# Setup and first attention of a two-layer gated cross-attention kernel as one unrolled stage

### What does this kernel compute?

```python
# x (32,100,256), ctx (32,1444,256), mask (32,1444): True = may be used
def xattn0(h, ctx, mask):
    scores = einsum('bsd,bmd->bsm', h, ctx) / sqrt(256)
    scores = where(mask[:, None, :], scores, -1e30)
    out = einsum('bsm,bmd->bsd', softmax(scores, -1), ctx)
    return where(any(mask, -1)[:, None, None], out, 0)

x = x + tanh(g_xattn[0]) * xattn0(layernorm(x), ctx, mask)
x = x + tanh(g_ffn[0]) * moe(layernorm(x))            # 16 experts, 4 for each token, and a shared one
x = x + tanh(g_xattn[1]) * xattn1(layernorm(x), ctx)  # the 54 best scores of a row are kept
x = x + tanh(g_ffn[1]) * ternary_ffn(layernorm(x))
```

### Which lines change?

`setup` and `attention(0, picked=True)` become `attend_picked`, one block with all 32 batches written out. Products are single fp32 ones on plain fp32 operands, so the high and low parts go. Maximum and exponentials read PSUM. Statistics are taken for four batches ahead of the first, and then batch by batch in the loop, before and after a batch's update. The picked biases are written to DRAM by chunk and fetched with four indirect DMAs; the places are turned into one partition by TensorE. There are six context buffers in place of two, and two of each operand and of each PSUM result. The semaphores are those of the expert stage, cleared after this one; three of that stage get semaphores of their own.

```diff
-    places_dram = nc.dram_tensor("places_dram", (B, SLOTS), I32, kind="Internal").ap()
+    chunk_bias_dram = nc.dram_tensor("chunk_bias_dram", (B * MC, P), BF16, kind="Internal").ap()
...
-        def setup():
+        def attend_picked():
...
+            W = SLOTS * P
+                picked_bias, pick_row = sb("picked_bias", [B, W], BF16), sb("pick_row", [B, B * S], BF16)
...
+                CR = [sb(f"CR{n}", [P, SLOTS, D]) for n in range(NCR)]
+                XHAT, XT = [sb(f"XHAT{n}", [P, D]) for n in range(2)], [sb(f"XT{n}", [P, KD, S]) for n in range(2)]
+                T = [sb(f"T{n}", [P, KD, W]) for n in range(2)]
+                PR, PT = [sb(f"PR{n}", [P, W]) for n in range(2)], [sb(f"PT{n}", [P, SLOTS, S]) for n in range(2)]
+                neg, total, inv, factor = sb("neg", [P, B]), sb("total", [P, B]), sb("inv", [P, B]), sb("factor", [P, B])
+                SP, OB, ring = [bank(f"S{n}") for n in range(2)], [bank(f"O{n}") for n in range(2)], [bank(f"ring{n}") for n in range(4)]
...
                 @blk.sync
                 def _(sp):
+                    def load_rows(n):
...
+                    load_rows(1)
+                    sp.wait_ge(bias_ready, 1)
+                    sp.dma_start(chunk_bias_dram.rearrange("(b c) p -> b c p", b=B), chunk_bias[:]).then_inc(bias_out, 16)
+                    sp.wait_ge(placed, 1)
+                    def load_context_parts(b):
+                        rows = [sp.value_load(places[0:1, n * B + b:n * B + b + 1], min_val=0, max_val=B * M - P) for n in range(SLOTS)]
+                        for n, row in enumerate(rows):
+                            sp.dma_start(CR[b % NCR][:, n, :], context_rows[bass.ds(row, P), :]).then_inc(ctx_in[b % NCR], 16)
+                    for b in range(B):
+                        if b >= NCR:
+                            sp.wait_ge(pv_done, b - NCR + 1)
+                        load_context_parts(b)
+                        if b in (1, 3):
+                            load_rows(b // 2 + 2)
...
                 @blk.gpsimd
                 def _(pool):
...
+                    pool.wait_ge(bias_out, 16)
+                    pool.wait_ge(bias_ready, 1)
+                    for n in range(SLOTS):
+                        pool.indirect_dma_start(picked_bias[0:B, n * P:(n + 1) * P], None, chunk_bias_dram,
+                                                bass.IndirectOffsetOnAxis(bias_row[0:B, n:n + 1], 0)).then_inc(biased, 16)
+                    pool.wait_ge(eps_done, 1)
+                    pool.tensor_tensor(RSTD[0:S, 0:4], VEPS[0:S, 0:4], MHALF[0:S, 0:4], ALU.pow).then_inc(rstd_done, 1)
+                    for b in range(4, B):
+                        pool.wait_ge(eps_done, b - 2)
+                        pool.tensor_tensor(RSTD[0:S, b:b + 1], VEPS[0:S, b:b + 1], MHALF[0:S, b:b + 1], ALU.pow).then_inc(rstd_done, 1)
...
+                    def turn_rows(b):
+                        pe.wait_ge(xhat, b + 1)
+                        out_ = take_ring("x", b)
+                        for k in range(KD):
+                            last = pe.transpose(out_[:, k * S:(k + 1) * S], XHAT[b % 2][0:S, k * P:(k + 1) * P], ident[0:S, 0:S])
+                        last.then_inc(ring_full, 1)
+                    def turn_context(b):
+                        pe.wait_ge(ctx_in[b % NCR], 16 * SLOTS * (b // NCR + 1))
+                        for k in range(KD):
+                            out_ = take_ring("k", b, k)
+                            for c in range(SLOTS):
+                                last = pe.transpose(out_[:, c * P:(c + 1) * P], CR[b % NCR][:, c, k * P:(k + 1) * P], ident[:])
+                            last.then_inc(ring_full, 1)
+                    def scores(b):
+                        pe.wait_ge(ring_free, filled("k", b, KD - 1))
+                        if b == 0:
+                            pe.wait_ge(biased, 16 * SLOTS)
+                            pe.wait_ge(consts, 9)
+                        if b >= 2:
+                            pe.wait_ge(probs, b - 1)
+                        for k in range(KD):
+                            pe.matmul(SP[b % 2][0:S, 0:W], XT[b % 2][:, k, :], T[b % 2][:, k, :], start=k == 0, stop=False)
+                        pe.matmul(SP[b % 2][0:S, 0:W], pick_row[:, cols(b, S)], picked_bias[:], start=False, stop=True).then_inc(scores_full, 1)
+                    def turn_probs(b):
+                        pe.wait_ge(probs, b + 1)
+                        out_ = take_ring("p", b)
+                        for c in range(SLOTS):
+                            last = pe.transpose(out_[:, c * S:(c + 1) * S], PR[b % 2][0:S, c * P:(c + 1) * P], ident[0:S, 0:S])
+                        last.then_inc(ring_full, 1)
+                    def weigh(b):
+                        pe.wait_ge(ring_free, filled("p", b))
+                        if b >= 2:
+                            pe.wait_ge(updated, b - 1)
+                        for c in range(SLOTS):
+                            last = pe.matmul(OB[b % 2][0:S, 0:D], PT[b % 2][:, c, :], CR[b % NCR][:, c, :], start=c == 0, stop=c == SLOTS - 1)
+                        last.then_inc(pv_done, 1)
...
+                    for t in range(-2, B):
+                        if 0 <= t + 1 < B:
+                            scores(t + 1)
+                        if t >= 0:
+                            turn_probs(t)
+                        if t + 2 < B:
+                            turn_rows(t + 2)
+                            turn_context(t + 2)
+                        if t == 0:
+                            pe.wait_ge(scalars, 2)
+                        if t >= 0:
+                            weigh(t)
                 @blk.scalar
                 def _(act):
+                    def empty(kind, b, n, out_, width, **how):
+                        act.wait_ge(ring_full, filled(kind, b, n))
+                        act.activation(out_, ring_of(kind, b, n)[:, 0:width].rearrange("p (c s) -> p c s", c=out_.shape[1]), ACT.Copy, **how).then_inc(ring_free, 1)
...
+                    for t in range(-2, B):
+                        if t >= 0:
+                            if t >= 2:
+                                act.wait_ge(pv_done, t - 1)
+                            empty("p", t, 0, PT[t % 2][:], SLOTS * S)
+                        if 0 <= t + 1 < B:
+                            act.wait_ge(neg_max, t + 2)
+                            if t + 1 >= 2:
+                                act.wait_ge(ring_full, filled("p", t - 1))
+                            act.activation(PR[(t + 1) % 2][0:S, :], SP[(t + 1) % 2][0:S, 0:W], ACT.Exp, bias=neg[0:S, t + 1:t + 2],
+                                           accum_out=total[0:S, t + 1:t + 2]).then_inc(probs, 1)
+                        if t + 2 < B:
+                            if t >= 0:
+                                act.wait_ge(scores_full, t + 1)
+                            empty("x", t + 2, 0, XT[t % 2][:], KD * S, scale=float(D) ** -0.5)
+                            for k in range(KD):
+                                empty("k", t + 2, k, T[t % 2][:, k:k + 1, :], W)
                 @blk.vector
                 def _(dve):
...
+                    def normalise(b):
+                        dve.wait_ge(rstd_done, 1 if b < 4 else b - 2)
+                        if b >= 2:
+                            dve.wait_ge(ring_full, filled("x", b - 2))
+                        dve.tensor_scalar(XHAT[b % 2][0:S, :], XN[0:S, b, :], MV[0:S, b, 0:1], RSTD[0:S, b:b + 1], ALU.subtract, ALU.mult).then_inc(xhat, 1)
+                    def greatest(b):
+                        dve.wait_ge(scores_full, b + 1)
+                        dve.tensor_reduce(neg[0:S, b:b + 1], SP[b % 2][0:S, 0:W], AX.X, ALU.max, negate=True).then_inc(neg_max, 1)
+                    def update(b):
+                        dve.wait_ge(pv_done, b + 1)
+                        dve.scalar_tensor_tensor(out=XN[0:S, b, :], in0=OB[b % 2][0:S, 0:D], scalar=factor[0:S, b:b + 1], in1=XN[0:S, b, :],
+                                                 op0=ALU.mult, op1=ALU.add).then_inc(updated, 1)
+                    def measure_out(b):
+                        dve.wait_ge(updated, b + 1)
+                        return linked(dve.bn_stats(stats[0:S, b, :], XN[0:S, b, :]))
...
+                    dve.tensor_reduce(act_c[:, 0:MC - 1], mask_u8[:, 0:(MC - 1) * P].rearrange("b (c p) -> b c p", p=P), AX.X, ALU.max)
+                    follow(dve.tensor_reduce(act_c[:, MC - 1:MC], mask_u8[:, (MC - 1) * P:M], AX.X, ALU.max))
+                    follow(dve.scalar_tensor_tensor(out=key[:], in0=act_c[:], scalar=32.0, in1=iota_c[:], op0=ALU.mult, op1=ALU.add))
+                    follow(dve.max(best[:], key[:]))
+                    follow(dve.tensor_scalar(ge[:], best[:], 32.0, None, ALU.is_ge))
+                    follow(dve.scalar_tensor_tensor(out=ids[:], in0=ge[:], scalar=-32.0, in1=best[:], op0=ALU.mult, op1=ALU.add))
```

(195 more changed lines are left out.)

33 lines of the change are left out of this document (11 added, 22 removed).

### What does the profiler show before the change?

One profiled execution on the slowest core, in us unless ns is written; L12 is line 12 of the kernel. 1 busy time (PEld: TensorE's weight loads), 2 busy tenths in 40 slices (PEclk: granted clock), 3 DMA queues, 4 the chain that ended last, 5 costly groups with the idle time before them and its releaser, 6 DMA issues. The chain is left out here.

```text
span 1652.2 us, 28519 instructions
## 1 busy us (share of the span) xinstructions
PE 1382.6 (84%) x8302; PEld 1142.3 (69%) x8302; DVE 1037.9 (63%) x3323; ACT 737.5 (45%) x1527; POOL 467.0 (28%) x426
## 2 busy tenths in 40 slices
PE   0576776488889699999994799999999999539997
PEld 0455655488888577777773587877778787429997
DVE  9577776454544434423323788988888887483665
ACT  0355554244444244444443455555555555115443
POOL 1333232265464400000005544354444511200000
PEclk9999999699999899999996899999999999759999
DMA  2222221433333335333335233333333320100011
GB/s 83 64 76 76 63 76 51 136 93 101 87 93 103 116 103 179 109 111 109 111 98 171 64 105 133 101 135 116 115 129 102 133 83 32 62 16 1 21 30 30
DMA packets 100944, 149.60 MB, mean 91 GB/s; under 512 B 17274, under 2 KB 88492, under 8 KB 96716
## 3 DMA queue, kind: packets, MB, share of 16 engines
q1 hardware_dynamic: 84428, 120.87, 23.1%
q0 software_dynamic: 16384, 27.11, 5.9%
HBM read 111.05 MB, written 36.83 MB: 89 GB/s over the span
## 5 line engine op out<-in xcount | busy, mean ns | idle before, releaser
L1095 POOL DMA_INDIRECT a1c_GY<-rows_y,POS x128 | 146.3, 1143 | 332.9 <-POOLq L2064 296.1
L1182 PE MATMUL a1c_O<-a1c_PT,a1c_CR 128*128 128x100 f32 x1536 | 198.6, 274 | 0.0
L1182 PEld LDWEIGHTS a1c_O<-a1c_PT,a1c_CR 128*128 128x128 f32 x1536 | 187.9, 194 | 0.9 <-ACT a1c_PT L1225 0.8
L1140 PE MATMUL a1c_S<-a1c_T,a1c_Q 128*100 128x482 f32 (+1 forms) x384 | 163.9, 577 | 1.8 <-ACT a1c_Q L1225 1.0
L2134 PE MATMUL e_GU<-WG,e_XT 128*128 x460 | 156.6, 463 | 0.5 <-issue 0.3
L2218 DVE TENSOR_TENSOR e_HS<-e_HS,e_GU 128x176 f32<-128x176 f32 x115 | 38.9, 338 | 184.4 <-ACT e_HS L2178 184.4
L1225 ACT ACTIVATE a1c_T<-a1c_ring 128x512 f32<-128x512 f32 x192 | 113.7, 599 | 90.7 <-PE a1c_ring L1164 90.0
L1107 POOL TENSOR_SCALAR a1c_sure<-a1c_left,a1c_fin,gains 100x1 f32<-100x1 f32 x32 | 61.1, 1911 | 266.7 <-DVE a1c_fin L1375 266.7
L1651 POOL DMA_INDIRECT rows_x<-m_XROW,POS x96 | 97.8, 1019 | 96.6 <-DVE m_XROW L1957 69.1
L457 POOL TENSOR_TENSOR a0p_NL<-a0p_CR,a0p_NH 128x1024 fp32r<-128x1024 f32 x32 | 75.2, 2350 | 156.1 <-ACT a0p_NH L661 156.1
L1164 PE MATMUL a1c_ring<-ident,a1c_CR 128*128 128x128 f32 x768 | 117.2, 280 | 2.4 <-ACT a1c_XT L1225 1.6
(11 more groups left out here) (367 smaller groups left out, 3564.4 us busy)
## 6 DMA issues: line engine op xcount, KB each, us to landing
a1c_CR<-in_ctx_dram SPq DMA_DIRECT2D x32, 1408.0 KB
a0p_CR<-in_ctx_dram SPq DMA_DIRECT2D x128, 128.0 KB, 2.1
e_XR<-rows_x SPq DMA_DIRECT2D x115, 136.0 KB, 2.1
rows_y<-e_YO SPq DMA_DIRECT2D x115, 128.0 KB, 1.7
a1c_CR<-_ffn_expert_gate_up_dram SPq DMA_DIRECT2D x16, 352.0 KB
XN<-in_x_dram SPq DMA_DIRECT2D x4, 800.0 KB
out_dram<-XN SPq DMA_DIRECT2D x8, 400.0 KB
a1c_CR<-n_L_ffn_expert_down_dram SPq DMA_DIRECT2D x16, 176.0 KB, 4.5
```

The costliest lines, as they stand in the source:

```text
L1095: pool.indirect_dma_start(GY[b % FLY][0:S, k, :], None, rows_y, bass.IndirectOffsetOnAxis(POS[0:S, b * TOP_EXPERTS + k:b * TOP_EXPERTS + k ...
L1140: last = pe.matmul(SP[n][0:S, 0:w], Q[:, k, :], T[:, k, c0:c0 + w], start=k == 0, stop=k == KD - 1)
L1182: last = pe.matmul(OB[:, k * S:(k + 1) * S], CR[b % NCR][:, c, k * P:(k + 1) * P], PT[:, c, :], start=c == 0, stop=c == MC - 1)
```

### How long did it take before?

| what | us |
|---|---|
| median of 3 runs (1656.94 to 1659.16) | 1657.23 |
| profiled execution, its own time | 1654.0 |
| its span in the profile | 1652.2 |
| setup: first instruction to the last statistics | 0.3 to 43.4 |
| first context turned on TensorE | 50.56 |
| last statistics of the first attention | 289.25 |
| first DVE instruction of the expert stage | 297.88 |
| TensorE busy from 100 to 250 us | 108.4 of 150 |
| VectorE busy from 100 to 250 us | 114.1 of 150 |
| ScalarE busy from 100 to 250 us | 81.7 of 150 |

### Did it help?

New time over old: 0.9466, so faster.

The changed kernel takes 1569.8 us, the median of four runs (1566.2 to 1571.59), against 1657.67 us before: a ratio of 0.9466, with a 95% interval of 0.9447 to 0.9485. That is 88 us less. The profiled span went from 1652.2 to 1564.5 us, and the granted clock of the whole from 0.943 to 0.950.

What follows compares the result with a forecast made beforehand. Handing high and low parts between engines, with two late-freed buffers, bound the old batches; the new loop takes 4.8 us. The stage ends at 21 + 32 x 4.8 + 3 = 178 us, saving 111 us: 1546 us, range 1520 to 1576.

Steps and rivals of the forecast that it cites:

- The direction: Whole kernel: faster by over 0.2% at a chance of 0.96, within 0.2% at 0.02, slower by over 0.2% at 0.02.
- The start: Setup before the batches: bias products and most statistics leave it, so the first scores come near 21 us.
- The term that was too small: TensorE's native product: 0.44 us for 482 columns, 0.47 us estimated for 512, 4 us of TensorE a batch.
- the loop: Each batch, from scores to the next scores: 4.8 us, with about 0.4 us of handovers in it.
- Scores and bias: First term of the batch's loop, ahead of the maximum: 1.25 us.
- the 2.45 us summed: Loop's later terms: exponentials 0.72 us, reading their sum about 0.2, token copy 0.35, two context copies of 0.59 us.
- the predicted 178 us: End of the first attention stage: 21 + 32 x 4.8 + 3 = 178 us in place of 289, saving 111 us.
- the miss of 24 us: Whole kernel: the time was forecast at 1546 us, against 1569.8 us measured.
- What binds a batch: New batch: ACT's 2.9 us and DVE's 3.5 us of work do not bind; SyncE nearly does, with loads 4.37 us apart.
- The feared way to end slower: Batches do not overlap and long unrolled code is fetched late: 8.7 us a batch, 1670 us in all; slower: chance 0.02.

### Why was the prediction right, and which of its terms was too small?

**The main cause.** The kernel became 88 us faster because the first scores start 31 us earlier (22.39 us in place of 53.93) and because a batch of the first attention fell from 7.5 to 5.6 us on average (180.0 us for 32). The start is read off the timelines: 48 bias products (13.91 us of VectorE) and the statistics of 32 batches (12.8 us) no longer stand ahead of the batches. The largest part of the batches' gain is the native fp32 products: with the three-pass products alone put back the kernel took 1602.4 us, 32.6 us more, and TensorE then stood 0.93 us a batch for the low parts that VectorE writes. Reading the scores from PSUM gave another 4 to 5 us, measured with the three-pass products in place. What is left of the 58.7 us, some 20 us, goes to the written-out order, the six buffers and the rest of the change together, which were not taken apart. The buffers have a part in it that is open in size: in the kernel before 39.9 us of TensorE's waits in this stage ended with a load, and with three buffers in the changed kernel it took 1726.8 us.

**The direction was right, and the mechanism holds for the part that was tested.** The prediction said that no engine was full before and that a batch was bound by handing high and low parts from engine to engine, with two context buffers that are freed late. Putting the parts back shows the first: TensorE is then busy for 41.3 of 50 us instead of all of them, and a batch takes 6.32 us in place of 5.33. That takes back 32 to 35 of the 58.7 us that the batches gained, a little over half. For the buffers the trace of the kernel before speaks, where SyncE stood 73.0 us for the low part of a context before it could load again, but no run gives it a price. The prediction said that all the gain lies on the path, since the stages behind start when this one ends: the rest of the kernel took 1354.9 us, against 1354.3 before.

**The start was nearly right.** First scores were put near 21 us and came at 22.39. VectorE's chain to the places and the biases was held up by 2.8 us: an instruction on 32 x 4 numbers took 3.00 us, and 0.16 us in the kernel before. It began at 5.21 and ended at 8.21 us, beside a GpSimd selection from 5.11 to 8.19 us. The Trainium skill ("SBUF — State Buffer", section "Who interferes with whom") says that VectorE and GpSimd share a pair of ports which one of them can hold for a whole instruction while the other waits. The trace agrees with that: 3.00 us beside 0.16, with both ends within 0.02 us of each other. Behind that chain came the bias write, GpSimd's four gathers and the first normalisation, for which TensorE stood until 19.40 us. Without the hold-up the first scores would have come near 19.6 us, an estimate from these numbers, so that 21 us was as close as it was is in part luck.

**The term that was too small is the native product.** The prediction read 0.44 us for a product of 482 columns, as 112.4 us over 256 rows, and put 0.47 us for 512 columns and 4 us of TensorE for a batch. But the later attention makes 2 x 3 score products in each of 32 batches, 192, and the trace has 384 rows for them (256 of one width and 128 of the other): each native fp32 product is two rows. The division gave half a product. Two score products took 1.81 us where 0.94 were counted, eight instructions of the weighted sum 1.73 us, and TensorE's work on a batch is 5.33 us and not 4. The Trainium skill ("FP8 and Floating Point Precision", section "TensorE Precision Notes") says that true fp32 takes four passes through the array. The trace agrees: 0.91 us for a native product of 512 columns and about 0.23 us for one fp32r pass of them, a ratio of 3.9.

**What that did to the loop.** The loop was summed to 4.8 us a batch and measured 5.33. Scores and bias took 2.15 us and not 1.25. From there to the exponentials took 1.06 us, a little more than the maximum's 0.68 us with a handover, because the exponentials also queue on ACT behind the copy of the turned weights, which the sum had left out. From the exponentials to the next scores took 2.12 us, less than the 2.45 us summed, because ACT's instructions overlap. So two errors met: the products cost 0.90 us a batch more than summed, and the rest of the loop some 0.35 us less. With half of the products left out, so that they have about the size that was predicted, a batch took 4.46 us and not 4.8, which bears this out. That the stage then ended at 175 us, close to the predicted 178 us, is in part luck: 11 us less in the batches were mostly used up by a later start (22.95 us and not 21), by slower first batches (five of them took from 25.60 to 53.75 us) and by the drain. Of the miss of 24 us in the whole kernel 32 x 0.53 = 17 us lie in the batches, what is left of the product's size after the other error; 1.4 us at the start, some 3 us in the first batches and the drain, and 1.8 us behind make up the rest.

**What binds a batch was too simple.** The prediction gave ScalarE 2.9 us and VectorE 3.5 us of work in a batch and said that neither binds, and its 4 us for TensorE lay under its loop of 4.8 us. VectorE's and ScalarE's work came out smaller, 2.7 and 2.3 us a batch (25.27 and 21.35 of 50 us), but TensorE's rose to the whole 5.33 us. TensorE has no idle time between 100 and 150 us in the changed kernel, which reads like a plain limit. It isn't one alone: with half of the weighted sum left out, 0.86 us of TensorE's work in a batch, the batch took 5.32 us in place of 5.33, and TensorE waited 0.61 us for the copy of the next context. The loop from scores through maximum, exponentials and copies stands within 0.1 us of TensorE's own work, and only what lies in both, the score products, moves the batch. The feared way to end slower, batches that do not overlap at 8.7 us each, did not come.

### What carries over to other kernels?

Before a duration is taken from another place in a trace, divide the rows by the operations that the code makes there: one product can be several instructions, and a mean of one row is then not a price. Products that cost an engine more can still be the faster ones if they take away a hand-over that the loop waits for. A full engine is not proof of the limit: look at how long before it is needed the next input arrives, since a loop just behind takes back whatever the full engine is relieved of.

### What did the runs show of the hardware that was not expected?

With three context buffers TensorE's turnings of the context stood for loads 29 times, and the granted clock was 0.82 from 100 to 200 us where it was 1.00 with six; a row of the weighted sum took 631 ns in place of 379. 0.82 is a mean between the two levels, 1.2 and 2.4 GHz. In one batch TensorE stood idle from 105.08 to 108.39 us, the granted clock was then 0.52 from 109.5 to 112.7 us, close to the lower level, and 1.00 again from 112.7 us on. So a stall cost twice here: 3.3 us of waiting, and 1.6 us more for the weighted sum behind it.
